# Fewer native fp32 pairs in blocks 2 to 7 of a two-layer graph network on eight cores

## What was changed

In blocks 3 to 7 pair 14 is no longer native, and pair 15 still is. In block 2 pairs 4 and 12 are no longer native, and 8, 14 and 15 still are. The seven pairs become split ones: ScalarE writes their high parts, GpSimd their low parts. Blocks 0 and 1 stay as they are.

```diff
-NATIVE = {b: (14, 15) for b in range(BLOCKS)}
+NATIVE = {b: (15,) for b in range(BLOCKS)}
 NATIVE[0] = tuple(range(UNITS))
 NATIVE[1] = (0, 1, 2, 3, 6, 9, 14, 15)
-NATIVE[2] = (4, 8, 12, 14, 15)
+NATIVE[2] = (8, 14, 15)

 LO_ON_VECTOR_GATED = (3, 7, 11)
 LO_ON_VECTOR = (5, 10)
```

## What the kernel has to compute

```python
h = jnp.maximum(_layernorm(x), 0.0)
# layer 0
inv_deg = 1.0 / (jnp.sum(adj, axis=1) + beta)
agg = adj @ h + beta[:, None] * h
x = x + (inv_deg[:, None] * agg @ kernel + bias)
h = jnp.maximum(_layernorm(x), 0.0)
# layer 1, both adjacency inputs are adj
messages = h @ W_msg + b_msg
logits = (messages @ W_q) @ (messages @ W_k).T / sqrt(128) + gate_bias
gates = sigmoid(logits) * adj * adj
aggregated = gates @ messages
updated = relu(concatenate([h, aggregated], axis=1) @ W_upd + b_upd)
x = x + (_layernorm(updated) * ln_gamma + ln_beta)
```

## Baseline

| | |
|---|---|
| time | 309.63 us (median of 3) |
| profiled execution | 307.56 us, span of its slowest core 305.7 us |
| TensorE (PE) busy | 288.3 us, 94% |
| VectorE (DVE) busy | 259.2 us, 85% |
| GpSimd (POOL) busy | 228.9 us, 75% |
| ScalarE (ACT) busy | 189.6 us, 62% |
| low parts on GpSimd (L1094) | 69, mean 2.62 us |
| low parts on VectorE (L903) | 20, mean 1.97 us |
| 80 to 115 us: PE, POOL busy | 35.00, 26.03 us |
| 115 to 150 us: PE, POOL busy | 34.59, 29.04 us |
| 150 to 185 us: PE, POOL busy | 34.82, 31.43 us |
| 185 to 220 us: PE, POOL busy | 34.67, 30.02 us |
| 220 to 245 us: PE, POOL busy | 25.00, 24.47 us |
| 245 to 270 us: PE, POOL busy | 25.00, 21.88 us |

### Profiler output for the unedited kernel

One profiled execution on the slowest core, in us unless ns is written; L12 is line 12 of the kernel. 1 busy time (PEld: TensorE's weight loads), 2 busy tenths in 40 slices (PEclk: granted clock), 3 DMA queues, 4 the chain that ended last, 5 costly groups with the idle time before them and its releaser, 6 DMA issues.

```text
span 305.7 us, 3868 instructions; the slowest of 8 cores (301.8 to 305.7 us)
## 1 busy us (share of the span) xinstructions
PE 288.3 (94%) x1183; PEld 199.2 (65%) x1183; DVE 259.2 (85%) x375; ACT 189.6 (62%) x293; POOL 228.9 (75%) x149
## 2 busy tenths in 40 slices
PE   7689799979999999999999999999999999999991
PEld 7343355646877658766887668765887678866541
DVE  3478977999999995999999997999899989994734
ACT  4555614566576646867499736784597746943740
POOL 3466893999995667978889969979899969950302
PEclk9999799999999999999999999999999999999997
DMA  6999999998689879999799969999899989940001
GB/s 130 328 369 279 343 330 341 317 339 280 225 271 284 272 185 244 193 366 301 184 323 289 346 219 226 285 369 323 250 176 357 340 270 233 311 202 0 0 0 34
DMA packets 18165, 77.46 MB, mean 253 GB/s; under 512 B 2145, under 2 KB 2401, under 8 KB 14946
## 3 DMA queue, kind: packets, MB, share of 16 engines
q1 hardware_dynamic: 16560, 71.97, 74.9%
q10 hardware_dynamic: 1586, 5.26, 7.3%
HBM read 76.96 MB, written 0.26 MB: 253 GB/s over the span
## 4 chain that ended last, share of the span: by engine, by line
PE 60%; DMA 21%; DVE 6%; POOL 4%; ACT 3%; SPq 3%; issue 2%; POOLq 0%; DVEq 0%; ACTq 0%
DMA adj<-in_adj_t 21%; PE agg_ps L450 10%; PE agg_ps L437 9%; PE agg_ps L433 9%; PE agg_ps L434 9%; PE gate_agg_ps L541 8%; POOL tile_lo L1094 3%; DVE deg_ps L889 2%; PE scr L496 2%; PE scr L484 2%; PE logit_ps L433 2%; PE logit_ps L437 2%; PE logit_ps L434 2%; PE agg_ps L468 1%; SPq L390 1%
## 5 line engine op out<-in xcount | busy, mean ns | idle before, releaser
L1094 POOL TENSOR_TENSOR tile_lo<-adj,tile_hi 128x1024 fp32r<-128x1024 f32 x69 | 179.2, 2621 | 30.4 <-ACT tile_hi L678 30.4
L889 DVE TENSOR_TENSOR deg_ps<-deg_ps,adj 128x1024 f32<-128x1024 f32 x112 | 137.4, 1227 | 10.0 <-DMA adj<-in_adj_t 3.0
L678 ACT ACTIVATE tile_hi<-adj 128x1024 fp32r<-128x1024 f32 x89 | 92.8, 1055 | 39.9 <-DMA adj<-in_adj_t 20.5
L433 PE MATMUL agg_ps<-tile_hi,h_hi 128*128 128x512 f32 x178 | 74.9, 421 | 0.0
L450 PE MATMUL agg_ps<-adj,msg 128*128 128x512 f32 x148 | 68.6, 604 | 5.2 <-DMA adj<-in_adj_t 5.2
L437 PE MATMUL agg_ps<-tile_lo,h_hi 128*128 128x512 f32 x178 | 70.0, 393 | 1.6 <-DVE tile_lo L903 1.6
L434 PE MATMUL agg_ps<-tile_hi,h_lo 128*128 128x512 f32 x178 | 69.4, 390 | 0.0
L450 PEld LDWEIGHTS agg_ps<-adj,msg 128*128 128x128 f32 x148 | 27.8, 194 | 36.3 <-issue 28.4
L903 DVE TENSOR_TENSOR tile_lo<-adj,tile_hi 128x1024 fp32r<-128x1024 f32 x20 | 39.3, 1966 | 0.8 <-ACT tile_hi L678 0.8
L437 PEld LDWEIGHTS agg_ps<-tile_lo,h_hi 128*128 128x128 f32 x178 | 33.4, 188 | 10.1 <-DVE tile_lo L903 2.1
L434 PEld LDWEIGHTS agg_ps<-tile_hi,h_lo 128*128 128x128 f32 x178 | 33.5, 188 | 8.6 <-issue 2.4
(11 more groups left out here) (127 smaller groups left out, 340.4 us busy)
## 6 DMA issues: line engine op xcount, KB each, us to landing
adj<-in_adj_t SPq DMA_DIRECT2D x80, 512.0 KB, 12.3
adj<-in_adj_t SPq DMA_DIRECT2D x25, 1024.0 KB, 10.7
gate_adj<-in_adj_t ACTq DMA_DIRECT2D x10, 512.0 KB, 10.1
x<-in_x SPq DMA_DIRECT2D x3, 512.0 KB, 13.9
gate_adj<-in_adj_t SPq DMA_DIRECT2D x2, 512.0 KB, 8.1
x<-in_x SPq DMA_DIRECT2D x2, 256.0 KB, 3.9
w_sb<-in_weights SPq DMA_DIRECT2D x1, 384.0 KB, 15.3
out<-node_a SPq DMA_DIRECT2D x2, 128.0 KB, 1.7
```

The lines of the kernel that those rows point to most:

```text
L433: pe.matmul(dst, w_hi, m_hi, start=start, stop=False)
L678: act.activation(tile_hi[:, tile_slot(unit), :, :], adj_unit(b, k), ACT.Copy).then_inc(hi_ready, 1)
L889: dve.tensor_tensor(deg_ps[:, :, :], deg_ps[:, :, :], here, ALU.add).then_inc(deg_added, 1)
L1094: pool.tensor_tensor(tile_lo[:, s, :, :], adj_unit(b, k), tile_hi[:, s, :, :].bitcast(F32), ALU.subtract).then_inc(lo_pool_ready, 1)
```

## Timing with the edit

The kernel needs nearly the same time, 0.48% more.

The changed kernel took 310.22 us (median of 20 runs, 309.41 to 314.02) against 309.14 us for the kernel before it in the same comparison (20 runs). The ratio is 1.0048, 95% interval [1.0027, 1.0070]: slower by about half a per cent, where 0.8 us faster was forecast. In microseconds, the two medians differ by 1.1 and the ratio stands for 1.5. The time lies in the range that was given, but on the other side of the time before.

A forecast was written before the change was run, and what follows sets the result against it. The prediction took TensorE to bound the kernel from about 80 us on. Seven pairs free 2.2 us of it, of which 0.8 was taken to reach the end: 309.6 - 0.8 = 308.8 us, range 306.9 to 311.3.

The forecast's parts named there:

- What TensorE gains: On TensorE, each pair turned from native (1.72 us) to split (1.40 us) frees 0.32 us; seven free 2.2 us.
- GpSimd's room: On GpSimd, 3.8 us of waiting a block takes one more low part of 2.4 to 2.6 us, leaving little over 1.
- The rival that the forecast named: GpSimd sets the pace, about 32.5 of a 33.3 us block; 0.5 us lost each, 311.5 us; slower by over 0.5%: 0.22.
- two more low parts for GpSimd: In block 2, GpSimd gets two of the seven added low parts, at a median of 2.40 us each.
- The transfers: Later low parts free places of the ring of ten later, with transfers already close to their limit; no separate size given.

## Review

### Why the prediction was wrong

**The main cause.** The kernel became slower because of the low parts added on GpSimd, in two ways, and not because of split pairs as such. In blocks 3 to 7 GpSimd's own work in a block grew from 30.3 to 33.5 us, past the 32.9 that TensorE would need. In block 2 it slowed VectorE's low parts beside it, for which TensorE then waited. With the low parts of the seven new pairs cut to a sixteenth and everything else of the change in place, the ratio was 1.0003 [0.9978, 1.0027] instead of 1.0048 [1.0027, 1.0070], and the mean span of the cores (from first to last instruction, over all cores and runs) was 303.0 us against 304.1 before; with the full low parts it was 306.1, in another comparison. The other way round, 3.2 us a block of idle work for GpSimd in blocks 3 to 7, with no pair changed, made the kernel slower by 0.83% [0.53, 1.12], and its blocks as long as GpSimd's round, 34.2 us.

**What TensorE gains was right.** The forecast took 0.70 us a chunk for split products, so 1.40 us a pair, and 1.72 us for a native pair, hence 0.32 us for each of seven pairs. With GpSimd's added time out, blocks 4 to 6 took 32.9 us instead of 33.2. In block 2, where two pairs changed, it took 32.8 us instead of 33.3 on the cores where a cut of VectorE's work took away TensorE's wait for it: some 0.5 of the 0.64 us that the forecast counts there. With only GpSimd's added time out, that block took 33.45.

**The step that failed: GpSimd's room.** The forecast said that one more low part of 2.4 to 2.6 us fits into 3.8 us of idle time a block. Both terms were mis-sized. The 3.8 us came from the slowest core, where GpSimd waited 10.8 us in that stretch and ScalarE, which makes its high parts, 4.8 us for transfers. Core 0, where ScalarE has no such wait, has 8.9, and one of its blocks shows 18.45 + 7.10 + 3.43 + 1.3 = 30.3 us of work in a round of 33.2, room for 2.9. And the added low part did not cost the median: eleven took 29.0 us a block and twelve 32.23, so 3.2 us, as four of the twelve took 3.3 to 3.4 us where it had been three of the eleven. The result is a round of 33.50 us without a gap, which is what blocks 4 to 6 took (33.48 to 33.51) with pair 14 of blocks 3 to 7 changed alone. TensorE alone would have needed 32.9. The rival that the forecast named, GpSimd setting the pace with twelve low parts, is what happened in blocks 4 to 6, but at 0.3 us a block more than before and not 0.5. Its 311.5 us was too much, and does not follow from its terms: six blocks at 0.5 us give 309.6 + 3.0 = 312.6, or 310.4 with the 2.2 us gained. The measured 0.48% slower, [0.27, 0.70], lies at the edge between "within 0.5%", which had the chance 0.41, and "slower by over 0.5%", which had 0.22. That the time fell inside the range is due to the range's width, as the sign was wrong.

**The step that was not there: VectorE in block 2.** The forecast spoke of block 2 only as two more low parts for GpSimd, which had room for them. But VectorE had none: on core 4 it worked 23.1 of the 24 us from 76 to 100 us before the change. Its own low parts there, which read two tensors of SBUF, took 1.22 and 1.21 us before and 2.35 and 1.94 with GpSimd busy beside them. The gate product came 1.9 us later, and TensorE waited 1.8 us for it before the second logits. With only block 2 changed, that block took 34.62 us instead of 33.28 and the mean span grew by 0.9 us; blocks 3 to 7 changed alone cost 0.5. With one of VectorE's low parts then cut, on the cores where it still ran beside GpSimd, the block took 33.6 us, the gate product came 0.9 us later than before the change, and TensorE waited 0.8 us. On the cores where it did not, the block took 32.8, the gate product came 0.1 us later, and TensorE did not wait.

How much of the whole change's loss belongs to block 2 is less clear. In its profiled execution only two cores waited 1.8 us there. On the six others, which had a lower granted clock in block 1, one low part of VectorE was slow instead of two, TensorE waited 0.6 to 0.7 us, and block 2 took 33.4 to 33.5 us. On the mean of its cores blocks 2 to 6 took 1.4 us more than before, 0.5 of it in block 2. And not all of block 2's loss is the added time: with the new low parts of GpSimd cut to a sixteenth, VectorE's second one still took 1.92 to 1.96 us there beside another of GpSimd's, and TensorE waited 0.6 to 0.7.

The Trainium skill's page "SBUF — State Buffer", section "Who interferes with whom", says that a VectorE instruction with two SBUF inputs contends with a GpSimd instruction that reads SBUF, and that the one which comes second waits for the first to finish. The trace agrees: with block 2 alone changed, VectorE's low part begun at 87.16 us on core 4 ended at 89.51, 1.1 us after GpSimd's had ended at 88.42, and alone it takes 1.2. The additions into the degrees, whose running sum lies in PSUM and which read one tensor of SBUF, had a mean of 1.23 us before and after.

**The transfers.** The forecast expected low parts that come late to free places of the ring late. On the slowest core the chain shows it, 28.86 us of low parts and then a transfer of 17.24. On core 0 the chain is GpSimd's work alone from 160 to 263 us, in rounds of 33.5 us. How much of the time comes through the ring was not separated.

**What stays open.** The two parts alone give ratios of 1.0005 and 1.0014, whose sum 1.0019 is below the 1.0048 of both, and the intervals are too wide to say whether they add up. With GpSimd's added time out, the mean span fell by 1.1 us, but the slowest core and the time did not: in its profiled execution core 6 took 301.1 us and core 3 306.0. Core 3 took 36.9 us for block 3 and core 6 34.6, and core 3's chain of waits holds a transfer of 20.21 us there; what would shorten the slowest core was not tried. Block 3 of the changed kernel took 35.45 us, more than before (34.95) and more than with either part alone (34.62 and 34.96); the cause stays open.

### What to carry to other kernels

Before moving work to an engine that "has room", write down its round in one block: all its instructions back to back on a core that does not wait for transfers, and the added one at what it costs where it will run. Here that was 3.2 us; at the mean after the change, 2.67, the sum would have been 33.0 and have looked like a near fit to 32.9. Compare it with the round that the bounding engine will have after the gain. Ask too which instructions of a third engine run beside the added ones and read the same memory, and what waits for them: here VectorE at 96% was slowed by GpSimd and held TensorE. When the slowest of eight cores decides, the mean span of all cores and the time of one block show effects that the ratio of whole runs hides, as long as cores in the same condition are compared; whether the time follows is another question, and here a gain of 1.1 us in the mean span did not reach it.

### What the runs showed of the hardware that was not expected

A wait of TensorE can cost more than itself. With only block 2 changed, TensorE waited 1.8 us near 96 us on six cores; on four of them the granted clock stayed at 1.00 and the block took 34.6 us, on two it fell right after and the block took 36.2. With GpSimd's added time in blocks 3 to 7 cut, five cores waited 1.8 us there, and one of them went the same way (36.2). Windows of 5 us on core 2 with only block 2 changed (the number before the last two is the granted clock):

```profile
90.00:95.00 5.00, 5.00 (x22) 3.48 (x21) 4.79 (x4) 4.99 (x9) 5.00 (x3) 1.00 0.92 260
95.00:100.00 5.00, 3.18 (x10) 2.25 (x9) 4.79 (x5) 0.00 (x0) 4.71 (x2) 0.77 0.99 259
100.00:105.00 5.00, 5.00 (x17) 3.40 (x17) 4.76 (x5) 4.01 (x5) 2.39 (x1) 0.89 0.90 296
```

TensorE was busy 3.18 of 5 us, and part of the next microseconds ran at 1.2 instead of 2.4 GHz, so these windows have a mean of 0.77 and 0.89.

The same happens at 65 to 70 us, in block 1, ahead of every pair that was changed: after an idle stretch at 60 to 65 us, six cores of the changed kernel's profiled execution had a granted clock of 0.66 to 0.68 there, and one core of the kernel before. The row for core 5 after:

```profile
65.00:70.00 5.00, 4.44 (x13) 3.15 (x13) 4.79 (x6) 1.06 (x1) 5.00 (x2) 0.67 0.96 297
```

In the other kernels it was two to five cores. So some of what sets these two profiles apart (block 1 took 34.85 us and not 33.41) is scatter of one execution each, and only the stretches after it were compared. A core that lost time there also waited less for the gate product in block 2 (0.7 instead of 1.8 us), as VectorE's first low part in that block then took 1.2 us and not 2.4.
